# Flamingo layer (cross-attention and a sign-weight feed-forward) on one core: transposes moved to DMAs, a fourth score bank, and another layout of the feed-forward part

**Profiler page.** The page is one execution under the profiler, slowest core; times in us unless marked ns, Lnnn a source line. Parts: engine busy times, 40 slices in busy tenths (PEclk is TensorE's granted clock), DMA queues, the critical chain, the costliest instruction groups (busy, mean ns, idle before and its releaser), DMA issues.

```text
span 223.7 us, 4972 instructions
## 1 busy us (share of the span) xinstructions
PE 192.9 (86%) x1809; PEld 113.9 (51%) x1809; DVE 183.4 (82%) x410; ACT 150.3 (67%) x253; POOL 98.9 (44%) x208
## 2 busy tenths in 40 slices
PE   5567969896798999999999865999789899899991
PEld 5535634453454556555555432433456466565661
DVE  7999878559999999999999997346849978978445
ACT  3375655984988798888889864349443883783760
POOL 3539776545688788888887150110310200200000
PEclk9999976999999999999999999699999999999998
DMA  4993000000000000000000000000000200201102
GB/s 99 294 360 120 1 1 4 4 6 1 1 6 1 6 3 6 6 4 4 3 6 4 4 3 1 4 1 0 3 0 0 94 3 19 76 3 47 48 3 94
DMA packets 10616, 7.54 MB, mean 34 GB/s; under 512 B 5088, under 2 KB 10336, under 8 KB 10592
## 3 DMA queue, kind: packets, MB, share of 16 engines
q1 hardware_dynamic: 8832, 6.95, 9.7%
q10 hardware_dynamic: 1760, 0.27, 0.8%
HBM read 4.86 MB, written 2.10 MB: 31 GB/s over the span
## 4 chain that ended last, share of the span: by engine, by line
PE 56%; DVE 29%; issue 6%; ACT 5%; POOL 2%; DMA 1%; ACTq 0%; DVEq 0%; POOLq 0%
PE PO L820 12%; PE PT L806 8%; PE PS L792 7%; DVE NM L598 7%; PE PQ L776 6%; PE PS L892 6%; PE PT L983 4%; PE PX L828 3%; DVE HP L592 3%; DVE YS L739 2%; DVE X L743 2%; DVE ST L558 2%; PE PO L983 2%; PE PX L983 2%; PE PX L841 2%
## 5 line engine op out<-in xcount | busy, mean ns | idle before, releaser
L426 ACT ACTIVATE P<-PT 128x512 f32<-128x512 f32 x128 | 72.4, 598 | 31.1 <-PE PT L806 29.9
L598 DVE TENSOR_REDUCE NM<-PS 128x4 f32<-128x512 f32 x128 | 83.9, 676 | 2.7 <-PE PS L792 1.8
L792 PE MATMUL PS<-KTA,QT 64*128 64x128 bf16 x512 | 46.7, 228 | 6.3 <-DVE NM L598 6.3
L806 PE MATMUL PT<-QT,KTA 64*128 64x512 f16 x128 | 44.8, 393 | 1.5 <-ACT P L426 1.5
L820 PE MATMUL PO<-P,VA 128*32 128x512 f32 x256 | 35.8, 632 | 0.0
L792 PEld LDWEIGHTS PS<-KTA,QT 64*128 64x128 f16 x512 | 29.1, 98 | 10.6 <-DVE NM L598 5.8
L892 PE MATMUL PS<-XT,UT 128*128 128x512 f16 x128 | 32.0, 380 | 0.0
L592 DVE TENSOR_TENSOR HP<-HF,HP 128x512 f16<-128x512 f32 x32 | 22.0, 688 | 11.9 <-ACT HP L399 11.7
L390 ACT ACTIVATE HF<-PS,UN 128x512 f32<-128x512 f32 x29 | 20.0, 689 | 16.7 <-PE PS L892 14.9
L258 POOL TENSOR_TENSOR X<-X,AO 128x128 f32<-128x128 f32 x32 | 13.9, 456 | 38.8 <-DVE AO L624 38.8
L806 PEld LDWEIGHTS PT<-QT,KTA 64*128 64x128 bf16 x128 | 11.9, 94 | 34.2 <-ACT P L426 17.0
(11 more groups left out here) (111 smaller groups left out, 271.1 us busy)
## 6 DMA issues: line engine op xcount, KB each, us to landing
out<-X SPq DMA_DIRECT2D x16, 128.0 KB, 1.7
X<-in_x SPq DMA_DIRECT2D x3, 512.0 KB, 10.1
UW<-in_L_ffn_up_weight SPq DMA_DIRECT2D x1, 1024.0 KB, 9.9
DW<-in_L_ffn_down_weight SPq DMA_DIRECT2D x1, 1024.0 KB, 9.9
QT<-MT SPq DMA_DIRECT2D x32, 8.0 KB
CTX<-in_ctx SPq DMA_DIRECT2D x1, 384.0 KB, 6.4
X<-in_x SPq DMA_DIRECT2D x1, 384.0 KB, 7.2
X<-in_x ACTq DMA_DIRECT2D x1, 128.0 KB, 2.6
```

What stands on the lines that cost most here:

```text
L426: nc.scalar.activation(P[t % 2][:, c, :], PT_[c % 2][:, :], ACT.Exp, scale=SCALE).then_inc(exp_done, 1)
L598: nc.vector.tensor_reduce(NM[b % 2][:, c // 4, c % 2, c // 2 % 2, :], PS_[u % 3][:, :].rearrange("p (g t) -> p g t", g=G), AX.X, ALU.max, ...
L792: last = nc.tensor.matmul(PS_[u % 3][:, g * 128:(g + 1) * 128], QT[b % 3][rows, c // 2, g * 128:(g + 1) * 128], KTA[rows, b, c // 2 * 128: ...
L806: nc.tensor.matmul(PT_[c % 2][:, :], KTA[rows, b, c // 2 * 128:c // 2 * 128 + 128], QT[b % 3][rows, c // 2, :], start=True, stop=True).the ...
```

**Old kernel.**

| | before |
|---|---|
| time, median of 3 | 226.52 us |
| profiled execution: its time, its span | 225.59 us, 223.7 us |
| busy TensorE, VectorE, ScalarE, GpSimd | 86%, 82%, 67%, 44% |
| granted TensorE clock, mean | 0.973 |
| chain that ended last | PE 56%, DVE 29%, issue 6%, ACT 5%, POOL 2%, DMA 1% |
| DMA of the span | 7.54 MB, 34 GB/s |

**Computes.**

```python
def attn(q, k, v):                     # q = layernorm(x), k = v = ctx
    qh = q.reshape(b, s, KVH, G, D).transpose(0, 2, 3, 1, 4)
    kh = k.reshape(b, s, KVH, D).transpose(0, 2, 1, 3)
    vh = v.reshape(b, s, KVH, D).transpose(0, 2, 1, 3)
    scores = jnp.einsum('bkgsd,bktd->bkgst', qh, kh) * scale
    attn = jax.nn.softmax(scores, axis=-1)
    return jnp.einsum('bkgst,bktd->bkgsd', attn, vh)   # back to b, s, e

def ffn(x, up_w, down_w, up_scale, down_scale, output_scale):
    hidden = jnp.einsum('bsd,hd->bsh', x, jnp.sign(up_w)) * up_scale
    hidden = jax.nn.relu(hidden)
    out = jnp.einsum('bsh,dh->bsd', hidden, jnp.sign(down_w)) * down_scale
    return out * output_scale

x = x + jnp.tanh(g_xattn[0]) * attn(_layernorm(x), ctx, ctx)
x = x + jnp.tanh(g_ffn[0]) * ffn(_layernorm(x), ...)
```

**Modification.** The query transposes of batches 2 to 15, the key transposes of batches 4 to 15, and all transposes of weight signs and tokens become transposing DMAs from SBUF to SBUF, all on SyncE's queue, which also carries the maxima (QT<-MT). QT has four buffers instead of three, and the scores four PSUM banks instead of three; maxima follow their scores by one unit more. In the feed-forward part the layer norm, its high and low halves and the last sum (but the last group's) go from VectorE and ScalarE to GpSimd; the outputs of two batches share one bank, with two sets of banks for alternate groups; six up steps, and the down steps 0 to 5, of the first group are placed within the last attention steps and their drain; the signs are made later; outputs are stored two batches at a time.

```diff
+        PSA = pb("PSA", [128, 1024], fp32)
+        PSB = pb("PSB", [128, 1024], fp32)
...
+        KBANK = [b[:, :].bitcast(bf16) for b in (PO, PX)]
+
+        QBANK = [PSU[3].bitcast(fp16), PT_[1][:, :].bitcast(fp16)]
+
+        QBANK1 = [b[:, :].bitcast(fp16) for b in PT_]
+
+        UB = [PSU[0], PSU[1], PO[:, :], PX[:, :]]
+
+        YB = [PSU[2:], [b[:, :] for b in PT_]]
...
+            def stacked(b, r):
+
+                sp.wait_ge(lo_ready, b + 2)
+                if b > 2:
+                    sp.wait_ge(qt_ld[r], 16 * (b - 2))
+                if b >= 4:
+                    sp.wait_ge(t_done, NC * (b - 4) + 4 * r + 4)
+                sp.dma_start_transpose(QT[b % 4][:, 2 * r:2 * r + 2, :].rearrange("p a (g n) -> p (a g) n", n=128),
+                                       QS[b % 2][:, 16 * r:16 * r + 16, :, :].rearrange(
+                                           "p h c r -> p (h c r)")).then_inc(qt_ld[r], 16)
+
+            def keys(i):
+
+                sp.wait_ge(k_twice, 2)
+                sp.dma_start_transpose(KTA[:, 2 * i:2 * i + 2, :].rearrange("p b (j n) -> p (b j) n", n=128),
+                                       KP[:, 2 * i * KVH:(2 * i + 2) * KVH, :, :].rearrange(
+                                           "p g o c -> p (g o c)")).then_inc(k_ld[i - 2], 16)
+
+            def shifts(b, hf):
+
+                sp.wait_ge(mt_ready, 2 * b + hf + 1)
+                sp.dma_start(QT[b % 4][ONE:128:32, 2 * hf:2 * hf + 2, :], MT[hf][:, :]).then_inc(m_ld[hf], 16)
+
+            def up_signs(h):
+
+                sp.wait_ge(sign_done, 4)
+                sp.dma_start_transpose(UT[:, 4 * h:4 * h + 4, :, :].rearrange("p k c n -> p (k c) n"),
+                                       SU[:, 4 * h:4 * h + 4, :].rearrange("p k f -> p (k f)")).then_inc(ut_ld, 16)
+
+            def down_signs(c):
+
+                sp.wait_ge(sign_done, 8)
+                sp.dma_start_transpose(DT[:, c, :, :], SD[:, c, :]).then_inc(dt_ld, 16)
+
+            def tokens(n, p):
+
+                sp.wait_ge((xh_ready, xl_ready)[p], n + 1)
+                if n >= 2 and p == 0:
+                    sp.wait_ge(up_done, HK * (n - 1))
+                sp.dma_start_transpose(XT[n % 2][:, p, :, :, :].rearrange("p i c n -> p (i c) n"),
+                                       XH[:, p, :, :].rearrange("p i f -> p (i f)")).then_inc(xt_ld[p], 16)
...
+            for t in range(-1, B + 1):
+                if t == -1:
+                    stacked(2, 0)
+                    stacked(2, 1)
+                if has(t, 0):
+                    shifts(t, 1)
+                    if has(t, 3):
+                        stacked(t + 3, 0)
+                if t == B - 2:
+                    tokens(0, 1)
+                if has(t, 1):
+                    shifts(t + 1, 0)
+                if t >= 0 and has(t, 3):
+                    stacked(t + 3, 1)
+                if -1 <= t <= 4:
+                    keys(t + 3)
+                if t in (8, 9):
+                    up_signs(t - 8)
+                if t in (12, 13):
+                    down_signs(t - 12)
+                if t == B - 3:
+                    tokens(0, 0)
+
+            for p in range(2):
+                tokens(1, p)
             for n in range(NG):
-                for i in range(GB):
-                    sp.wait_ge(y_ready, n * GB + i + 1)
-                    sp.dma_start(out[n * GB + i, :, :], X[:, n * GB + i, :]).then_inc(stored, 16)
-            sp.wait_ge(stored, 16 * B)
+                if n < 2:
+                    for p in range(2):
+                        tokens(n + 2, p)
...
-                pool.wait_ge(qtr_done, 2 * b - 2)
+                if b < 4:
+                    pool.wait_ge(qtr_done, 2 * b - 2)
+                else:
+                    for r in range(2):
+                        pool.wait_ge(qt_ld[r], 16 * (b - 3))
...
+            def apply_batches(n, i0, i1):
+
+                pool.wait_ge(rs2_ready, n + 1)
+                for i in range(i0, i1):
+                    b = n * GB + i
+                    last = nc.gpsimd.tensor_scalar(XN[:, i, :], X[:, b, :], MV2[:, b, 0:1], RS2[:, b:b + 1],
+                                                   ALU.subtract, ALU.mult)
+                last.then_inc(xn_ready, 1)
+
+            def high_group(n):
+
+                pool.wait_ge(xn_ready, 2 * n + 2)
+                if n:
+                    pool.wait_ge(xt_ld[0], 16 * n)
+                nc.gpsimd.tensor_copy(XH[:, 0, :, :], XN[:, :, :]).then_inc(xh_ready, 1)
+
+            def low_group(n):
+
+                pool.wait_ge(xh_ready, n + 1)
+                if n:
+                    pool.wait_ge(xt_ld[1], 16 * n)
+                nc.gpsimd.tensor_tensor(XH[:, 1, :, :], XN[:, :, :], XH[:, 0, :, :], ALU.subtract).then_inc(xl_ready, 1)
+
+            def add_outputs(n, h):
+
+                pool.wait_ge(ys_ready, 2 * n + h + 1)
+                xi = X[:, n * GB + 2 * h:n * GB + 2 * h + 2, :]
+                nc.gpsimd.tensor_tensor(xi, xi, YS[:, 2 * h:2 * h + 2, :], ALU.add).then_inc(y_ready, 1)
...
+                if t == B - 6:
+                    root_group(0)
+                if t == B - 4:
+                    apply_batches(0, 0, 2)
+                    apply_batches(0, 2, 4)
+                    high_group(0)
                 if t == B - 3:
-                    pool.wait_ge(ve2_ready, 1)
-                    nc.gpsimd.tensor_tensor(RS2[:, :], VE2[:, :], HALF[:, 0:GB], ALU.pow).then_inc(rs2_ready, 1)
+                    low_group(0)
+                if t == B - 2:
+                    root_group(1)
+                    apply_batches(1, 0, 2)
+                    apply_batches(1, 2, 4)
+                if t == B - 1:
+                    high_group(1)
+                    low_group(1)
...
-            def stacked_out(b, r):
-
-                act.wait_ge(qtr_done, 2 * b + r + 1)
-                if b >= 3:
-                    act.wait_ge(t_done, NC * (b - 3) + 4 * r + 4)
-                nc.scalar.copy(QT[b % 3][:, 2 * r:2 * r + 2, :].rearrange("p a n -> p (a n)"),
-                               PQh[:, 0:1024]).then_inc(qt_ready[r], 1)
...
+            def first_hidden(g):
+
+                act.wait_ge(un_ready, 1)
+                act.wait_ge(up_done, g + 1)
+                if g >= 4:
+                    act.wait_ge(down_done, g - 3)
+                nc.scalar.activation(HP[g % 4][:, 0, :], UB[up_bank(g)], ACT.Relu,
+                                     scale=UN[:, g:g + 1]).then_inc(hh_ready, 1)
...
+                    if 3 <= t <= 10 and c == 5:
+                        sign((t - 3) // 4, (t - 3) % 4)
+                    if (t, c) in ((B - 2, 2), (B - 2, 5), (B - 2, 7), (B - 1, 1), (B - 1, 4), (B - 1, 7)):
+                        first_hidden({2: 0, 5: 1, 7: 2}[c] if t == B - 2 else {1: 3, 4: 4, 7: 5}[c])
...
-            def signs_out(i):
-
-                dve.wait_ge(wtr_done, i + 1)
-                dst = UT[:, i, :] if i < FC else DT[:, 4 * (i - FC):4 * (i - FC) + 4, :].rearrange("p k n -> p (k n)")
-                nc.vector.tensor_copy(dst, SBANK[i][:, 0:1024]).then_inc(wt_dve, 1)
...
-            def apply_group(n):
-                dve.wait_ge(rs2_ready, n + 1)
-                for i in range(GB):
-                    last = nc.vector.tensor_scalar(XN[:, i, :], X[:, n * GB + i, :], MV2[:, i, 0:1], RS2[:, i:i + 1],
-                                                   ALU.subtract, ALU.mult)
-                last.then_inc(xn_ready, 1)
-
-            def low_group(n):
-                dve.wait_ge(xh_ready, n + 1)
-                nc.vector.tensor_tensor(XH[:, 1, :, :], XN[:, :, :], XH[:, 0, :, :], ALU.subtract).then_inc(xl_ready, 1)
-
-            def tokens_out(n, p, first):
-                dve.wait_ge(xtr_done, 2 * n + p + 1)
-                if p == 0 and not first:
-                    dve.wait_ge(up_done, HK * n)
-                nc.vector.tensor_copy(XT[:, p, :, :].rearrange("p c n -> p (c n)"), PQh[:, 0:1024]).then_inc(xt_ready, 1)
...
+            def first_low(g):
+                dve.wait_ge(hh_ready, g + 1)
+                if g >= 2:
+                    dve.wait_ge(hl_ready, g - 1)
+                nc.vector.tensor_scalar(HF[g % 2][:, :], UB[up_bank(g)], UN[:, g:g + 1], 0.0, ALU.mult,
+                                        ALU.max).then_inc(hfd_ready, 1)
+                dve.wait_ge(hfd_ready, g + 1)
+                hidden_low(g)
+
+            def outputs(n, h):
+
+                dve.wait_ge(y_done, 2 * n + h + 1)
+                if n:
+                    dve.wait_ge(y_ready, 2 * (n - 1) + h + 1)
+                nc.vector.tensor_tensor(YS[:, 2 * h:2 * h + 2, :], YB[n % 2][h].rearrange("p (i f) -> p i f", f=E),
+                                        CS[:, :].rearrange("p (o f) -> p o f", o=1).to_broadcast([128, 2, E]),
+                                        ALU.mult).then_inc(ys_ready, 1)
...
-                    if 0 <= NC * (t + 1) + c + 4 < NC * B:
-                        maxima(NC * (t + 1) + c + 4)
```

(139 more changed lines are left out.)

299 lines of the change are left out of this document (107 added, 192 removed).

**Predicted.** VectorE was taken to bind the attention stretch and TensorE the feed-forward groups. Savings of 8.5, 3.5 and 3.7 us, together 15.7 off 226.5, gave 211 us, 8 times in 10 between 202 and 231.

**Outcome.** The edit saved 8.2% of the run time.

The changed kernel takes 207.97 us (median of 4 runs, 206.51 to 209.56), the kernel before 226.29 us beside it: ratio 0.9179, 95% interval 0.9107 to 0.9251. That is 18.3 us less. Some executions of a kernel are 1 to 2% longer than its shortest ones, so single microseconds between two medians are weak evidence. The profiled execution has a span of 205.6 us, at a mean granted TensorE clock of 0.935.

What follows compares the result with a forecast made beforehand.

Steps and rivals of the forecast that it cites:

- VectorE binds the attention stretch: Attention stretch: VectorE still binds after losing a 0.679 us copy per batch; about 13 batches at 0.65 us, 8.5 us.
- A batch takes 7.3 us and falls to 6.6: Attention stretch: 87 maxima of 60 to 140 us are 10.9 batches, about 7.3 us each, falling to about 6.6.
- TensorE's own 1.24 us a batch: Attention stretch: two sets of query transposes a batch leave TensorE, 0.62 us a set, 1.24 us.
- the attention term: Attention stretch: the forecast saving over about 13 batches, 0.65 us each, 8.5 us.
- The fourth bank adds little: Attention scores: a fourth score bank lets TensorE run further ahead and adds little by itself.
- 3.5 us at the border: Between 133 and 140 us: four sign sets gone (2.5 us) and norms made earlier on GpSimd, 3.5 us.
- 3.7 us from token sets: Feed-forward groups 1 to 3: two token sets each leave TensorE, 3.7 us.
- The transposing DMAs may be slow: SyncE's queue, attention: 5 us transposes delay shifts, batches 10 us or more, kernel near 254 us; slower by over 1%: 0.20.

Runs made afterwards that it cites:

- the DMAs and both orders: Kernel before with query and key transposes as DMAs, value sums' second half one unit later on TensorE, and GpSimd's step reordered: 213.31 us, ratio 0.9359.
- the DMAs and the later sums: Kernel before with query and key transposes as DMAs and the second half of the value sums one unit later in TensorE's order: 214.27 us, ratio 0.9416.

**Why the prediction was right in its sum and wrong in its main term.**

Main cause. The kernel became 18.3 us faster (226.29 to 207.97 us), and the query and key transposes as DMAs are what carries most of it: with these alone moved, the kernel before went from 228.17 to 216.99 us, and with these alone put back, a three-bank form of the changed kernel went from 209.3 to 223.94 us. Within them the keys come first: moving the six later sets of keys alone gave 226.37 to 220.04 us, 6.3 us, all before the fifth batch.

The forecast was 211 us, within 202 to 231. The time lies in the range and the direction was right. Step by step:

- VectorE binds the attention stretch, so dropping its 0.68 us copy shortens each of 13 batches by 0.65 us, 8.5 us in all. This step missed in its mechanism. With the queries' and keys' transposes gone and nothing else changed, the steady period, the time from one batch to the next, stayed 6.53 us to the hundredth. VectorE was no longer full (17.68 us busy in 19.58, where it had been 19.25): it idled 0.5 us a batch for scores that stood behind 1.07 us of value sums in TensorE's order. That hold and the load of the engines had lain at nearly the same 6.5 us, and a busy share of 98% showed only one of them. Moving the sums by one unit, a line that the prediction did not look at, gave 5.97 us for the batches without a slip, and 214.27 us of 228.25. With the new orders in place, the load counts: putting the transposes back on the engines took the period from 5.96 to 6.45 us, 0.49 us a batch where 0.65 was forecast. An idle copy of 0.68 us put into VectorE's program raised it from 5.96 to 6.36 us, with VectorE busy 18.96 of 19.07 us.
- A batch takes 7.3 us and falls to 6.6. This was misread: it spread the 87 maxima of 60 to 140 us evenly, and that stretch holds slower batches at both of its ends (7.9 us from 60.54 to 68.45, 9.6 us from 128.32 to 137.96). The steady period was 6.53 us before the change, already below the forecast 6.6, and went to 5.97.
- TensorE's own 1.24 us a batch counted as no limit. Nearly right for the changed kernel: sixteen idle transposes per batch put back, without copies, cost 0.3 us a batch, and 1.3 us in all by the medians (210.59 against 209.3 us) or 2.3 by the spans, at which TensorE was full. In the kernel before TensorE had no idle time in the steady stretch either (19.58 of 19.58 us). The load of both engines lay close together; neither alone explains the old period.
- The six sets of key transposes were not in the sum at all. That is the term that was missing, 6.3 us. The rows of 60 to 140 us, from which the sum was built, don't hold the stretch in which they act: from 20 to 60 us VectorE was busy 32.19 us of 40 before and 37.73 us with the keys as DMAs. It had stood in its order before key sets that TensorE had not finished, and the maxima stood behind them. So the attention term came out at 14.9 us (228.25 to 213.31 us with the DMAs and both orders; 12.4 us by the profiled spans) instead of 8.5.
- The fourth bank adds little. Right as far as can be seen: 209.3 us without it, 0.917 of the kernel before beside it, against 0.918.
- 3.5 us at the border between the attention and the feed-forward part, and 3.7 us from token sets that leave TensorE in the later groups. The sum of the two was too large, and the border is where it fell short. The kernel with the old feed-forward part, the DMAs of queries and keys and both orders stands at 0.9359 of the kernel before, the changed kernel at 0.9179, so all the rest is worth about 4 us; by the profiled spans it is 5.7 us (211.3 and 205.6). By the marks in these two traces, the changed kernel is 1.1 us behind at batch 12 (116.27 and 115.18 us), gains 2.4 us from there to the output factors of the first group (158.19 and 159.50 us), and 4.4 us from there to the end. So the later groups gave somewhat more than was forecast, and the border together with what was lost on the way to it gave 1.3 us instead of 3.5. At the border TensorE waits twice (timeline of the changed kernel):

```profile
112.11 4.84 POOL L375 TENSOR_SCALAR XN<-X,MV,RS 128x256 f32<-128x256 f32 x4
...
119.02 0.23 PE L928 MATMUL PX<-IDH,MP 128*32 128x128 f16 x1 [2.81 <-POOL MP L361]
...
126.49 1.86 PE L952 MATMUL PSA<-XT,UT 128*128 128x512 f16 x4 [3.23 <-issue]
```

  GpSimd's four norms take 4.84 us and stand ahead of its work on the maxima, for which TensorE waits 2.81 us. At 126.49 the first up step has waited 3.23 us. The profile names no releaser, but the step waits in the program for both token DMAs, and the second is issued at 123.33; such a DMA lands after 3.1 us, at about 126.4. This is read from the trace and was not tried.

  Group to group the outputs were 16.01 us apart before; in the changed kernel they are 16.23 and 14.60 us apart (158.19, 174.42, 189.02). In both of these intervals VectorE's subtractions are slowed beside GpSimd's; the first:

```profile
162.71 0.69 DVE L692 TENSOR_TENSOR HP<-HF,HP 128x512 f16<-128x512 f32 x1 [1.02 <-ACT HP L546]
...
164.32 3.44 SPq L252 DMA_TRANSPOSE XT<-XH  x2
164.38 2.13 POOL L391 TENSOR_TENSOR XH<-XN,XH 128x1024 f16<-128x1024 f32 x1
164.45 4.29 DVE L692 TENSOR_TENSOR HP<-HF,HP 128x512 f16<-128x512 f32 x2 [1.04 <-ACT HP L546]
...
166.47 1.71 POOL L397 TENSOR_TENSOR X<-X,YS 128x512 f32<-128x512 f32 x1
167.12 0.28 PE L969 MATMUL PT<-DT,HP 128*128 128x256 f16 x1 [0.53 <-DVE HP L692]
167.15 0.69 ACT L537 ACTIVATE HF<-PSA,UN 128x512 f32<-128x512 f32 x1 [1.00 <-DVE HP L692]
...
169.71 1.02 PE L952 MATMUL PO<-XT,UT 128*128 128x512 f16 x4 [1.55 <-issue]
```

  Two subtractions of VectorE take 4.29 us beside GpSimd's work, where one takes 0.69 us alone, and TensorE and ScalarE wait for them. 2.62 us of such a subtraction lie on the chain that ended last, twice, once in each interval. What the first interval has beyond the second is TensorE's wait of 1.55 us before 169.71, the first up step of the next group. Its second token DMA can't be issued before GpSimd's subtraction ends at 166.51, and such a DMA lands after 3.1 us, at about 169.6. That this DMA ends the wait is read from the trace and was not tried.
- The transposing DMAs may be slow and hold up the maxima's DMAs (the shifts) on the same queue. The DMA was estimated at 2.5 us and lands after 3.1 us, though its packets took 24 ns each and not 39. That is under the bound of 3.3 us between shifts that the prediction named, but not under half of the new period (2.98 us). In the steady stretch of the changed kernel almost nothing waits for a shift. Elsewhere this rival came true in a small way: 3.0% of the span, 6.2 us, lie on the chain that ended last as shifts that have not landed. The larger piece is where the transposes of the weight signs join the queue. A shift issued behind a query transpose (82.94) and a sign transpose (84.22) takes 3.92 us, and TensorE idles 1.63 us for it:

```profile
84.22 1.34 SPq L239 DMA_TRANSPOSE UT<-SU  x1
...
85.61 0.53 SPq L234 DMA_DIRECT2D QT<-MT  x1
...
89.58 0.39 PE L894 MATMUL PT<-QT,KTA 64*128 64x512 f16 x1 [1.63 <-DMA QT<-MT]
```

  That batch takes 7.52 us instead of 5.97. That the sign transpose is the cause is read from the trace and was not tried by itself; query transposes alone can do it too, as in the kernel before with the DMAs and the later sums a shift that landed after 3.55 us made one batch 7.10 us long. The next batch of the changed kernel takes 8.69 us; there the extra work of VectorE stands, the group's norms and the output factors, one of which takes 1.58 us beside GpSimd's low queries:

```profile
97.77 1.65 POOL L311 TENSOR_TENSOR QS<-Q,QS 128x768 f16<-128x768 f32 x1
98.00 1.58 DVE L674 TENSOR_SCALAR CS<-DS,OSC,fac 128x256 f32<-128x256 f32 x1
```

So the sum came near (15.7 us forecast, 18.3 measured) in part by luck: a missing term of 6.3 us and a period that fell only with a new order in TensorE's program stood against a border term that was too large.

What stays open: which loop between TensorE and ScalarE fixes the 6.53 us exactly. The runs show that the place of the value sums releases it, not each link of it. At batch 4 the changed kernel is 2.2 us ahead of the kernel before with the DMAs and both orders (64.12 and 66.30 us), and no run says which of the remaining parts gives that. A faster or slower DMA queue was not tried either.

**What to carry to other kernels.**

A period at which two engines look full (98% and 100% busy here) can have a further limit right beside it, in the order of one engine's program; taking load off the busy engine then gives nothing until the order is mended as well, so look at what the freed engine will wait for first. Build the sum from every stretch in which the removed work runs: one-off work early in an in-order pipeline, which stands between the work of two engines, can be dearer per instruction than the same work in steady state (six sets of key transposes cost 6.3 us, the two query sets of a steady batch, with their copies, 0.49 us). And when elementwise work moves to GpSimd, price VectorE's instructions beside it as well.

**What the runs showed of the hardware.**

- VectorE's subtraction of two operands in SBUF (HP<-HF,HP, 128 x 512) took 679 to 693 ns in all 32 cases before; in the changed kernel the median is 693 ns and the longest 2614 ns. The long ones run beside GpSimd's tensor_tensor (XH<-XN,XH, 2.13 us, and X<-X,YS); beside its norms (XN<-X, tensor_scalar) the same subtraction took 690 to 720 ns. A VectorE operation with one SBUF tensor and per-partition scalars (CS<-DS) went from 411 to 1576 ns beside a GpSimd tensor_tensor; it runs once. VectorE's maxima, which read PSUM, stayed at 670 ns (676 before) with GpSimd as busy. The Trainium skill, "GPSIMD Engine Reference", section "Specifications", lists GpSimd's SBUF interfaces as shared with VectorE, with contention for VectorE instructions that have two SBUF inputs or run in a 2-port mode; the trace agrees for the two-input case, 2614 against 690 ns.
- GpSimd's layer norm (128 x 256, tensor_scalar) takes 1397 ns in the mean (median 1226), VectorE's took 407 ns.
- A transposing DMA of 128 x 1024 fp16 holds SyncE's issue for 1.23 us and lands after 3.1 us; eight tiles on TensorE took 0.62 us, besides the copy out. The Trainium skill, "VectorE: DVE Perf Modes", section "The three transpose paths", gives 1309 ns for one 128 x 128 tile by DMA and 390 ns on TensorE. No run here has a DMA of one tile; for eight in one DMA the trace shows 3.1 us, 0.39 us a tile, and eight in a row on TensorE took 0.62 us, 0.08 us a tile.
